# A gated delta-rule kernel: the block being solved in PSUM, the decay sums on GpSimd, the gate on VectorE

### What is the reference?

```python
q = l2norm(silu(h @ Wq)); k = l2norm(silu(h @ Wk)); v = silu(h @ Wv)      # 8 heads of 64
beta_e = sigmoid(h @ Wb) * m          # m: the token is routed to expert e
g_e = where(m, -exp(A_log) * softplus(h @ Wa + dt_bias), 0)
def step(S, x):                       # over the tokens
    S = S * exp(g)
    delta = (v - k @ S) * beta
    S = S + outer(k, delta)
    o = (q * 64 ** -0.5) @ S
core = sum over e of w_full[e] * o[e]
core = core * rsqrt(mean(core * core, -1) + 1e-5) * o_norm_weight * silu(h @ Wg)
out = h + core @ Wo
```

### What was edited?

The block that DVE is solving is first copied into PSUM (`now`) and worked on there; each finished row is written back to `arena`. The weights are copied to PSUM once a chunk. The sums of the decay logs move from DVE into POOL's `logs`. The core is multiplied by the gate on DVE (`half_gate`) straight from PE's banks; before, ACT copied it to SBUF and POOL multiplied. PE forms the next values ahead of the projection, and the order of ACT, of POOL's side tasks and of the table loads follows.

```diff
 
-    yield from ((("values", 0), len(FIRST)), (("scores", 0), 24), (("scores", 1), 24), (("scores", 2, 0), 12), (("gates", 0), 8),
-                (("scores", 2), 12))
+    yield from ((("values", 0), len(FIRST)), (("scores", 0), 24), (("scores", 1), 24), (("scores", 2, 0), 12), (("scores", 2), 12),
+                (("gates", 0), 8))
     for c in range(1, NC):
         if c == 2:
             yield ("scores", 3), 12
         yield from ((("core", c - 1, 0), 8), (("core", c - 1, 1), 8))
         if c == 1:
             yield ("scores", 3, 0), 12
-        yield from ((("project", c - 1), 8), (("values", c), 8), (("gates", c), 8))
+        yield from ((("values", c), 8), (("project", c - 1), 8), (("gates", c), 8))
 
 
 def phase_ends():
@@ -303,7 +303,7 @@
         pre_done, exp_done, lb_done, beta_done, chosen_done, routed = (sem(n) for n in ("pre_done", "exp_done", "lb_done", "beta_done", "chosen_done", "routed"))
         sq_q, turned, nin_done, inv_done, coef_done, s1_zero, x_zero, kqs_zero = (sem(n) for n in ("sq_q", "turned", "nin_done", "inv_done", "coef_done", "s1_zero", "x_zero", "kqs_zero"))
         s1_out, kqs_in = [sem("s1_out%d" % n) for n in range(2)], sem("kqs_in")
-        mask_made, logs_made, sums_made, decays_made = (sem(n) for n in ("mask_made", "logs_made", "sums_made", "decays_made"))
+        mask_made, sums_made, decays_made = (sem(n) for n in ("mask_made", "sums_made", "decays_made"))
 ...
@@ -779,7 +779,6 @@
 
             def norms(c):
 
-                log_and_exp()
 ...
             def scored(c, part):
 
-                log_and_exp()
 ...
             def decays(c, part):
 
-                log_and_exp()
                 act.wait_ge(sums_made, 2 * c + 2 - part)
 ...
             def core(c, r):
 
-                log_and_exp()
                 for j in range(4):
                     o = filled(4) if j == 0 else 4 + (o - 3) % 4
                     f(sq[:, j, :], psum[:, o, :], ACT.Square).then_inc(core_sq, 1)
-                    f(vbuf[:, 2048 * r + 512 * j:2048 * r + 512 * j + 512], psum[:, o, :], ACT.Copy).then_inc(bank_free, 1)
+                act.wait_ge(bank_free, ends["core", c, r] - 4)
                 act.wait_ge(gated, 2 * c + r)
 ...
             first_values()
             scores(0)
+            log_and_exp()
             decays3(0)
             norms(0)
             decays(0, 1)
             scored(0, 1)
             scored(0, 0)
             scores(1)
+            log_and_exp()
             decays(0, 0)
             scores(2, 0)
-            gates(0)
+            log_and_exp()
             norms(1)
             scores(2, 1)
+            gates(0)
+            log_and_exp()
             scored(1, 1)
             decays3(1)
             decays(1, 1)
@@ -880,28 +880,23 @@
             for c in range(1, NC):
                 if c == 2:
                     scores(3, 1)
+                    log_and_exp()
                 core(c - 1, 0)
                 decays(c, 0)
                 core(c - 1, 1)
+                if c + 1 < NC:
+                    norms(c + 1)
                 if c == 1:
-                    norms(2)
                     scores(3, 0)
-                    log_and_exp()
+                values(c)
                 residual(c - 1)
-                if c == 1:
-                    scored(2, 1)
-                    decays3(2)
-                    decays(2, 1)
-                values(c)
                 gates(c)
-                if c == 2:
-                    norms(3)
-                    scored(3, 1)
-                    decays3(3)
-                    decays(3, 1)
+                log_and_exp()
                 if c + 1 < NC:
+                    scored(c + 1, 1)
+                    decays3(c + 1)
+                    decays(c + 1, 1)
                     scored(c + 1, 0)
-            log_and_exp()
             last_squares(0)
             act.wait_ge(gated, 2 * NC - 2)
             last_inverse(0)
 ...
-                last.then_inc(logs_made, 1)
+                link(last)
+                for k in range(1, 4):
+                    for b, (a, n) in enumerate(BLOCKS):
+                        if a and (b < UPPER) == bool(part):
+                            w = 2 * (ROWS - a)
+                            x = [ar(PA0 + PAST_AT[b] + i * w, (PAST_AT[-1], 2), (1, w)) for i in (k - 1, k)]
+                            last = tt(x[1], x[1], x[0], ALU.add)
+                    if k < 3:
+                        link(last)
+                last.then_inc(sums_made, 1)
 ...
@@ -1005,14 +1009,14 @@
                     link(tt(below, below, ar(D30[c % 2] + 8 * r, (0, r), (1, 8)), ALU.mult))
                     if c and r == 28:
                         logs(c, 0)
-                    if c and r == 20:
+                    if c and r == (20, 14, 20)[c - 1]:
                         gate(c - 1, 0)
-                    if c and r == 14:
+                    if c and r == (11, 6, 11)[c - 1]:
                         gate(c - 1, 1)
-                    if c + 1 < NC and r == 9:
+                    if c + 1 < NC and r == (9, 9, 5)[c]:
                         logs(c + 1, 1)
                         logs3(c + 1)
-                    if c == 1 and r == 5:
+                    if c + 1 < NC and r == 3:
                         keys(c + 1)
 ...
             def gate(c, half):
 
                 pool.wait_ge(rs_done, 2 * c + half + 1)
-                for j in range(4):
-                    g = GT[:, j, 16 * half:16 * half + 16, :].rearrange("p b t -> p (b t)")
-                    last = tt(g, g, vbuf[:, 2048 * half + 512 * j:2048 * half + 512 * j + 512], ALU.mult)
-                link(last)
                 for j in range(4):
                     g = GT[:, j, 16 * half:16 * half + 16, :].rearrange("p b t -> p (b t)")
 ...
@@ -1050,8 +1050,6 @@
                 solve(c)
                 weighed(c)
                 if c + 1 < NC:
-                    if c != 1:
-                        keys(c + 1)
                     rows(c + 1)
 ...
                 if c == 0:
-                    sums(0, 1)
                     turn_scores(1)
                     dve.wait_ge(turned, 4)
 ...
-            def sums(c, part):
-
 ...
-                last.then_inc(sums_made, 1)
 ...
+                link(nc.vector.tensor_copy(ps(2 * S + 384, (1, 4 * T)), weigh[:, c % 2].rearrange("p h x -> p (h x)")))
                 for b, (a, n) in enumerate(BLOCKS):
 ...
+                    def now(hh, s, m=None):
+                        at = 3 * S + 192 * hh if a else (3 - hh) * S
+                        return ps(at + (s - a) * w, *([] if m is None else [(w, m)]), (1, w))
+
+                    for hh in range(2):
+                        after(hh)
+                        if hh and not a:
+                            dve.wait_ge(head_step[0], steps_to(c, 6))
+                        done(hh, nc.vector.tensor_copy(now(hh, a, n), col(hh, a, n)))
                     for r in range(a + n - 1, a - 1, -1):
                         mask = ar(M0 + MASK_AT[b] + (r - a) * w, (1, w))
                         for hh in range(2):
                             after(hh)
-                            done(hh, stt(col(hh, r), col(hh, r), bk[:, c % 2, hh, r:r + 1], mask, ALU.mult, ALU.mult))
+                            done(hh, stt(col(hh, r), now(hh, r), bk[:, c % 2, hh, r:r + 1], mask, ALU.mult, ALU.mult))
                         for s in range(r - 1, a - 1, -1):
                             for hh in range(2):
                                 if s == r - 1:
                                     after(hh)
                                 k0 = KK0[c % 2] + 992 * hh + 32 * r + s
-                                done(hh, stt(col(hh, s), col(hh, r), arena[:, k0:k0 + 1], col(hh, s), ALU.mult, ALU.add))
+                                done(hh, stt(now(hh, s), col(hh, r), arena[:, k0:k0 + 1], now(hh, s), ALU.mult, ALU.add))
                         if r > a:
                             for hh in range(2):
                                 after(hh)
-                                x = col(hh, a, r - a)
+                                x = now(hh, a, r - a)
                                 done(hh, tt(x, x, ar(ST0 + STEP_AT[-1] * hh + STEP_AT[b] + (r - a - 1) * w, (0, r - a), (1, w)), ALU.mult))
                     if a:
-                        past = [ps(2 * S + 240 * hh, (w, n), (1, w)) for hh in range(2)]
+                        past = [ps(2 * S + 192 * hh, (w, n), (1, w)) for hh in range(2)]
                         for hh in range(2):
                             after(hh)
                             done(hh, tt(past[hh], col(hh, a, n), ar(PA0 + PAST_AT[-1] * hh + PAST_AT[b], (w, n), (1, w)), ALU.mult))
                         for hh in range(2):
-                            done(hh, nc.vector.tensor_copy(ps(2 * S + 240 * hh + n * w, (1, w)),
+                            done(hh, nc.vector.tensor_copy(ps(3 * S + 384 + 48 * hh, (1, w)),
```

(54 more changed lines are left out.)

### What did one profiled run look like?

The page is one execution under the profiler, slowest core; times in us unless marked ns, Lnnn a source line. Parts: engine busy times, 40 slices in busy tenths (PEclk is TensorE's granted clock), DMA queues, the critical chain, the costliest instruction groups (busy, mean ns, idle before and its releaser), DMA issues. The chain is left out here.

```text
span 707.0 us, 14805 instructions
## 1 busy us (share of the span) xinstructions
PE 420.5 (59%) x5688; PEld 302.1 (43%) x5688; DVE 604.2 (85%) x1888; ACT 320.3 (45%) x552; POOL 337.3 (48%) x655
## 2 busy tenths in 40 slices
PE   5894864984698515265990097634960642980357
PEld 3772653752375204231780056312830411850327
DVE  5977575395999999999999999999939999999533
ACT  5143426965856336196430175650373650270160
POOL 2551013003987244798718355289826899700000
PEclk9898585997798856567795588655995655995577
DMA  9200000000029001600100001600000000000003
GB/s 202 91 1 2 0 1 0 1 4 1 21 96 173 15 0 62 108 15 0 62 1 0 0 1 63 122 1 1 0 1 0 3 2 0 1 0 0 3 1 116
DMA packets 35414, 20.72 MB, mean 29 GB/s; under 512 B 25616, under 2 KB 31120, under 8 KB 35216
## 3 DMA queue, kind: packets, MB, share of 16 engines
q1 hardware_dynamic: 35344, 19.78, 11.6%
HBM read 11.45 MB, written 8.32 MB: 28 GB/s over the span
## 5 line engine op out<-in xcount | busy, mean ns | idle before, releaser
L1401 DVE SCALAR_TENSOR_TENSOR arena<-arena 128x58 f32<-128x58 f32 (+6 forms) x368 | 119.7, 384 | 0.0
L518 PE MATMUL psum<-hnT,keep 128*128 128x512 f32 x128 | 67.3, 674 | 53.1 <-ACT kqs L750 50.1
L1437 DVE TENSOR_TENSOR psum<-psum,arena 128x200 f32<-128x200 f32 (+5 forms) x192 | 86.2, 492 | 0.0
L1441 DVE TENSOR_TENSOR arena<-arena,psum 128x200 f32<-128x200 f32 (+5 forms) x192 | 84.8, 481 | 0.0
L1395 DVE SCALAR_TENSOR_TENSOR arena<-arena,bk 128x58 f32<-128x58 f32 (+6 forms) x232 | 68.2, 333 | 4.3 <-ACT arena L799 4.3
L615 PEld LDWEIGHTS psum<-keep,gbuf 128*128 128x128 f32 x248 | 58.5, 311 | 17.6 <-issue 9.0
L518 PEld LDWEIGHTS psum<-hnT,keep 128*128 128x128 f32 x128 | 26.4, 217 | 88.0 <-ACT kqs L750 56.6
L1005 POOL TENSOR_TENSOR arena<-arena 128x240 f32<-128x240 f32 (+14 forms) x120 | 55.4, 462 | 9.4
L1004 POOL TENSOR_TENSOR arena<-arena 128x240 f32<-128x240 f32 (+14 forms) x120 | 55.4, 461 | 9.4
L615 PE MATMUL psum<-keep,gbuf 128*128 128x128 f32 x248 | 56.3, 381 | 5.1 <-DVE gbuf L1480 5.1
L571 PE MATMUL psum<-arena,vbuf 32*64 32x32 f32 x1536 | 22.3, 262 | 62.2 <-DVE arena L1460 42.9
(11 more groups left out here) (226 smaller groups left out, 1048.4 us busy)
## 6 DMA issues: line engine op xcount, KB each, us to landing
scratch<-s SPq DMA_DIRECT2D x24, 256.0 KB, 2.8
arena<-scratch SPq DMA_DIRECT2D x24, 256.0 KB, 5.7
arena<-in_xT_dram SPq DMA_DIRECT2D x3, 672.0 KB
out_dram<-h SPq DMA_DIRECT2D x7, 256.0 KB, 2.0
keep<-in_late_dram SPq DMA_DIRECT2D x1, 1453.5 KB, 6.7
arena<-in_early_dram SPq DMA_DIRECT2D x1, 896.0 KB, 5.0
arena<-in_xT_dram SPq DMA_DIRECT2D x1, 588.0 KB
out_dram<-h SPq DMA_DIRECT2D x1, 192.0 KB, 1.9
```

The lines of the kernel that those rows point to most:

```text
L518: mm(psum[:, o, :], wproj[1 - w][:, c * 128:(c + 1) * 128], hnT[:, b:b + 4].rearrange("p b j t -> p (b j t)"), start=True, stop=True).then ...
L1401: done(hh, stt(col(hh, s), col(hh, r), arena[:, k0:k0 + 1], col(hh, s), ALU.mult, ALU.add))
L1437: done(hh, tt(ps(S * hh, (w, a), (1, w)), ps(2 * S + 240 * hh + k * w, (0, a), (1, w)), key(hh, a + k, (1, a), (0, w)), ALU.mult))
L1441: done(hh, tt(col(hh, 0, a), col(hh, 0, a), ps(S * hh, (w, a), (1, w)), ALU.add))
```

### How fast was the old version?

| | before |
|---|---|
| median of 3 runs | 711.79 us |
| the profiled execution, its own time | 708.61 us |
| span of its trace | 707.0 us |
| busy over the span: DVE / PE / POOL / ACT | 604.2 / 420.5 / 337.3 / 320.3 us |
| from 176 to 620 us, the four solves: DVE / POOL busy | 429.6 / 294.7 us |
| idle of DVE before L1327, waiting for ACT | 10.8 us, once |
| table loads of ACT (L654) | 30, 38.5 us |

### What was predicted before the run?

VectorE was taken to bound the kernel in the four solves: 111 us less and 31 more make 80 us off it, with 10 us put on new waits. The forecast was 642 us, between 622 and 672.

### Did it help?

New time over old: 0.8732, so faster.

The changed kernel took 621.16 us, median of 4 runs (616.97 to 621.74), against 711.52 us before (4 runs, 706.24 to 711.93): a ratio of 0.8732, 95% interval 0.8676 to 0.8788. That is 90 us less by the medians. The profiled execution's span fell from 707.0 to 620.2 us.

The account below looks back on a forecast made before the run.

Parts of the forecast that it names:

- the latency of the chain: Rival: narrow VectorE operations are bound by their dependent chain, unrelieved by PSUM; about 726 us; slower by over 1%: 0.04.
- VectorE is the path of the solves: In the four solves, VectorE is busy 430 of 444 us, so work leaving it leaves the time if feeders keep up.
- The narrow operations, at 0.29 to 0.33 us each before, go to about 0.2 us with an operand in PSUM: On the solved block: multiply-adds 50 us less, row scalings 24 us less, step multiplications 16 us less.
- The sums leave VectorE; copies of the block and the weights and the gate come: Work moved on VectorE: sums 20.9 us less; block copies about 15, weight copies 1, gate multiplications about 15 us more.
- 80 us off VectorE in all: VectorE's total: 111 us less and 31 us more, so 80 us off, not all of it arriving.
- GpSimd may hold the turn, VectorE's hand-over of the coefficients at the solve's end: At the solve's end: GpSimd, at some 87 us a solve, is nearly as long as VectorE and may hold the turn.
- 10 us of new waits: 10 us for GpSimd's length, VectorE waiting on PE and ScalarE for the gate, and ScalarE's decays made behind the projection.
- the gate's 15 us on VectorE: 24 multiplications by the gate, at 0.6 to 0.68 us each, add about 15 us to VectorE.

### Why was the prediction wrong on the size, and right on the direction?

The main cause of the 90 us is that VectorE's small operations with two SBUF reads were standing still while GpSimd worked, and now mostly don't, since one operand lies in PSUM. The kernel before, with GpSimd's own solve left out and no VectorE instruction changed, fell from 706.4 to 642.7 us; the changed kernel, with the same left out, fell only from 621.2 to 614.6 us. In the trace of the kernel before without that solve, 8-column multiply-adds in SBUF took 0.54 us each on average while GpSimd worked and 0.16 us right after, beside an idle one; their count and their dependent chain were the same, so the latency of the chain is not the cause. The Trainium skill states it in "SBUF — State Buffer", section "Who interferes with whom": a VectorE instruction with two SBUF inputs contends with a GpSimd instruction that reads SBUF, one with at most one SBUF input, outside the modes in which it uses both of its port pairs, does not. The traces agree: the multiply-adds fell from 119.7 to 67.8 us, while the multiplication into the past, the one operation on the block that still reads twice from SBUF, rose from 13.9 to 16.9 us (12.3 us without GpSimd's solve).

The prediction said 642 us, 622 to 672. It was measured at 621.2 us, just outside on the fast side, 21 us faster than the likeliest case. Step by step:

- **VectorE is the path of the solves.** Right: its busy time fell by 87.9 us and the span by 86.8. The stretch was misread, though: the four solves ran from 178 to 662 us, 483 us and not 444, and take 397 us now. VectorE was busy for 471 of the 483 us, the same share as read, and the sum does not use the stretch.
- **The narrow operations, at 0.29 to 0.33 us each before, go to about 0.2 us with an operand in PSUM.** Right, and well sized: the multiply-adds gave 51.9 us (50 predicted), the row scalings 20.4 (24), the steps 15.5 (16).
- **The sums leave VectorE; copies of the block and the weights and the gate come.** Right by line: 20.9 us less; 14.3 us of block copies, 1.2 of weight copies and 14.9 of gate more (15, 1 and 15 predicted).
- **80 us off VectorE in all.** Mis-sized by 8 us. Added by line, VectorE's groups fell by 77 us (663.0 to 585.7, all rows summed). But a line's busy time holds the tail that it shares with the next line's first operation; these shared tails grew from 58.8 us (663.0 less 604.2) to 69.4 us, so the engine's busy time fell by 87.9 us. The sum went by lines and left this out.
- **GpSimd may hold the turn, VectorE's hand-over of the coefficients at the solve's end.** It did not: it was busy for 63 to 74 us of each solve's 93 to 103 us, and VectorE's idle time before the turn stayed at 0.4 us.
- **10 us of new waits.** This is the step that failed most. New waits did come, 13.1 us of them: 8.4 for ScalarE's decays, 3.0 for the squares that the gate needs, 1.7 for the keys. Two of the named causes were right: the gate's new place, and the decays, which ScalarE makes behind the projection; with GpSimd's solve left out VectorE still waited 9.4 us for them, so it is not GpSimd that makes them late. But the new order also removed 10.8 us, where VectorE had waited for the inverse norms behind the gates of chunk 2, and 4.3 us at the first solve. Both stood in the list of waits before; only the cost side was priced. Some 3 us more of idle time lie ahead of the solves, and net VectorE's idle time rose by 1.1 us, not by 10.

Beyond these two terms, 8 and 9 us of the 21, 4 us are the difference between the fall of the medians (90.4 us) and of the traced spans (86.8 us).

What the prediction did not see is that the parts act on one another. With the block alone put back in SBUF the kernel took 661.4 us: PSUM is worth about 40 us net on top of the rest, not the 75 us that the sum gave it (90 us of relief less 15 of copies). Two things make the difference. The three groups of narrow operations rose by 64 us and not by 90, since without PSUM the rest of the change had already taken 23 us off the multiply-adds; 18 of these came back when the gate went back to GpSimd as well. And a VectorE that has less to do waits more: of the 54.5 us of busy time that PSUM saves, 12.4 us were lost again as idle time. The same is seen with the sums put back on VectorE: its busy time rose by 18.7 us, its idle time fell by 8.8 us, and the kernel took 631.3 us, only 10 us more.

And the gate's 15 us on VectorE, booked as a cost, were repaid: with the gate back on GpSimd the kernel was 13 us slower (634.3 us), since GpSimd then delays projection, decays and the next solve. With the block in SBUF too it took 680.2 us, 19 us more than with the block alone in SBUF, since VectorE is held up directly. The remaining step, from these 680.2 us to the 709.3 us of the kernel before beside it, belongs to the sums, the weights in PSUM, and the order of norms, decays and table loads. In the traces it is 16.6 us of VectorE's busy time and 10.9 us of its idle time; the wait of 10.8 us for the inverse norms is gone there too, with the gate undone, so that part is the order's. How the rest divides was not tried apart.

The difference of medians between a variant and the changed kernel is uncertain by some 3 to 5 us, as the kernel before took 706.4 to 711.5 us beside them. The 64 us were measured against a kernel before timed beside the variant.

### What carries over to other kernels?

Where VectorE and GpSimd run side by side, look at the mean of VectorE's smallest two-input operations while GpSimd is busy and while it is idle; if they differ, one operand in PSUM frees them, at the price of a copy (14.3 us for the 56 here, and 14.0 without GpSimd's solve, so it is not held up itself). Price the effect from the neighbour's work too: less or shorter work on GpSimd gives part of the same gain, so the parts of such a change are not added. When a change moves work about, write down the waits that the old order has at those places before adding new ones, and sum by an engine's busy time, not by that of its lines.

### What did the runs show of the hardware?

- One long GpSimd operation lets one small two-read VectorE operation through: before the change, four VectorE operations of 16 and 32 columns in a row took 1.28, 1.31, 1.31 and 1.30 us, each beside one GpSimd multiplication of 1.27 us and ending 0.03 to 0.05 us after it. So the loss goes by GpSimd's operation length as much as by VectorE's count. The section "Summary: rules for kernel authors" of "SBUF — State Buffer" in the Trainium skill says that of two such operations the second to issue waits until the first has finished; the trace agrees.
- The loss was mostly VectorE's: GpSimd's 512-column multiplications took 1267 to 1283 ns on average in all traces, whatever VectorE's operands were. Its 8-column ones took 208 ns with the block in PSUM, 219 ns before the change and 242 ns with the block alone back in SBUF.
- VectorE's reads decide it, not its writes: the two costliest groups after the change (L1435 and L1431) both read one operand from PSUM and one from SBUF; the first writes SBUF, the second PSUM. They were busy for 85.9 and 87.2 us with GpSimd's solve beside them, 85.2 and 86.6 us without it. The multiplication into the past writes PSUM and reads twice from SBUF, and one of 96 columns took 1.22 us beside a GpSimd operation of 1.26 us. A scalar per partition that is read from SBUF does not count as one of the two: the multiply-adds after the change read it, one operand in SBUF and one in PSUM, and took 0.25 us each beside GpSimd's operations of 1.27 us.
